# Turning the residual and h by transposing DMAs from SP in the gradient steps of a two-layer kernel

## The chip, the cores and the metric

One core of a Trainium2 chip runs the whole program in one launch. The metric is the device time of an execution in microseconds. The kernel before took 1155.49 us (median of three runs, 1155.14 to 1156.67). The engines are TensorE (PE, with its weight loads PEld), VectorE (DVE), ScalarE (ACT), GpSimd (POOL) and SyncE (SP, which here only issues DMAs).

## The reference, cut to what matters

The program computes four blocks: an attention with a local convolution, a feed-forward part in simulated FP4, a block that trains a small gated network on its own keys and values, and a mixture of eight experts. The change is in the third. There k, q and v (4096 tokens of 128 numbers) come from a projection. Three matrices, gate and val (128 by 512) and proj (512 by 128), are trained on them for two steps:

```
def loss_fn(p):
    h = jax.nn.swish(k_ttt @ p['gate']) * (k_ttt @ p['val'])
    pred = h @ p['proj']
    return jnp.mean((pred - v_ttt) ** 2)
for _ in range(TTT_STEPS):          # 2
    grads = jax.grad(loss_fn)(theta)
    theta = {kk: _muon_update(theta[kk], grads[kk]) for kk in theta}
```

`_muon_update` orthogonalises a gradient by five Newton-Schulz iterations and takes 0.1 of it from the matrix. All is in float32.

## The kernel before, in words

Each engine has a program of its own, written out by hand; semaphores ("signals" in the code, each with a counter that an instruction raises) order them. Nothing is planned by a scheduler. An engine works through its program in order: an instruction that waits holds up all behind it on that engine.

A gradient step (stage) treats the 4096 tokens as 32 tiles of 128, in eight groups of four. For each group the turned k (features by tokens, `kT_l`) and the k rows (tokens by features, `k_l`) are loaded from DRAM into one of two slots each. SP issues these loads in `load_k` (lines 888 to 892): it waits until `b` of the last tile in the slot is done, issues turned k, waits until `gV` of that tile is done, issues the k rows. TensorE awaits both together (`group_loaded`, line 1912).

For a tile n TensorE makes a (`hidden_a`, turned k by gate), b (`hidden_b`, turned k by val), the prediction (`predict`, four products with the turned h as weights), dh (`grad_hidden`, the turned residual by the turned proj), and three gradients that add up in PSUM over all tiles: gP (`grad_proj`, residual and h), gG (`grad_gate`, k rows and da), gV (`grad_val`, k rows and db). ScalarE makes the sigmoid of a. VectorE makes s, h, the slopes u, w and m, the residual dp (prediction less v), and from dh the two products da and db.

Two operands have to be turned from tokens by features to features by tokens. The residual is turned on TensorE (`turn_residual`, line 1878, a product with the identity) and copied out of PSUM by ScalarE (`residual_turned`, line 1520). h is turned by a DMA: POOL copies it apart into its two 16-bit halves (`split`, line 1186), ScalarE issues a transposing DMA (`turn_halves`, line 1500), which turns 128 by 128 blocks of 16-bit numbers, and ScalarE joins the halves (`halves_joined`, line 1508). Only the h of tiles 0 and 1 are turned on TensorE.

TensorE runs two tiles ahead with a and b. Its step n (`tile_`, line 1891) is, in this order:

```
hidden_a(n+2); grad_gate(n-1); predict(n); grad_val(n-1)
turn_residual(n); hidden_b(n+2); grad_hidden(n); grad_proj(n)
```

At the start of a group the wait for the loads stands in front of `hidden_a(n+2)`. The first two tiles and the last six are written out, those between are a loop of three times eight (`by_tiles`, line 520, for the other engines). Between the two stages lie the Newton-Schulz iterations, and SP fills a DRAM buffer for a later stage (`fill_rows`).

Of the kernel before, what the change touches and what calls it, by code (L numbers as in the profile page):

```python
# [10 lines left out]
U16 = mybir.dt.uint16  # L11
# [4 lines left out]
P = 128  # L16
# [19 lines left out]
def build(nc, L0_attn_x, L0_attn_W_pe, L0_attn_b_pe, L0_attn_stt_energy, L0_attn_W_fc, L0_attn_gamma,  # L36
# [18 lines left out]
    with ExitStack() as ctx:  # L55
# [145 lines left out]
        def band_rows(b, g):  # L201
# [159 lines left out]
        t_m = view(o7, 2, HID)  # L361
        GR = view(o7 + 2 * HID, 3, HID)
        GT = view(o7 + 5 * HID, 3, HC, P)
        junk = view(o7 + 8 * HID, HID)
        o7 += 9 * HID
# [11 lines left out]
              ("a", "sig", "s", "b", "h", "hT_mm", "hT", "pred", "dp", "dpT_mm", "dpT", "dh", "u", "w", "m", "da", "db", "gP", "gG", "gV")}  # L377
        h_split = gate_mm.again(NT)
        h_turned = k_saved[0].again(NB // 2)
# [120 lines left out]
        pair_in = [band_saved[q].again(NB) for q in range(NQ)]  # L500
        last_in = [x_in[0].again(1), x_in[1].again(1), band_in[3].again(HG * NB), first_in.again(N_FIRST),
                   k_load[0].again(NB * STEPS), k_load[1].again(NB * STEPS), q_load[0].again(NB // 2), q_load[1].again(NB // 2)]
# [17 lines left out]
        def by_tiles(engine, body):  # L520


            body(0, 0)
            body(1, 1)
            with engine.Fori(0, 3) as i:
                for c in range(2, 10):
                    body(8 * i + c, c)
            for n in range(26, NT):
                body(n, n)


# [281 lines left out]
        def _(sp):  # L813
# [73 lines left out]
            for r in range(STEPS):  # L887
                def load_k(g, s):
                    sp.wait_ge(tt["b"].sem, tt["b"].at(r * NT + (g - 1) * TPB))
                    sp.dma_start(kT_l[:, s, :], kT_dram[bass.ds(g, 1)].rearrange("g p t -> (g p) t")).then_inc(k_load[s].sem, k_load[s].unit)  # L890
                    sp.wait_ge(tt["gV"].sem, tt["gV"].at(r * NT + (g - 1) * TPB))
                    sp.dma_start(k_l[:, s].rearrange("p c d -> p (c d)"), k_dram[bass.ds(g, 1)].rearrange("g p t -> (g p) t")).then_inc(k_load[s].sem, k_load[s].unit)
                if r:
                    for g in range(NB):
                        load_k(g, g % 2)
                        if g == 1:
                            fill_rows()
                else:
# [84 lines left out]
        def _(pool):  # L983
# [225 lines left out]
            bias_added(6)  # L1209
            bias_added(7)  # L1210
# [36 lines left out]
        def _(act):  # L1247
# [245 lines left out]
            for r in range(STEPS):  # L1493
# [1262 lines left out]
```

## Time and profile before

| | us |
|---|---|
| profiled execution | 1155.08 |
| its span, first to last instruction | 1153.3 |
| TensorE busy (share of the span) | 979.9 (85%) |
| VectorE busy | 818.2 (71%) |
| ScalarE busy | 528.5 (46%) |
| POOL busy | 483.8 (42%) |
| granted TensorE clock, mean over the span | 0.945 of full |

Busy shares are means over all stages. The two gradient stages lie between 385 and 594 us and between 617 and 826 us. The chain that ended last says which engine's work set the time; a group of instructions is listed by its line, and all of TensorE's products in the gradient stages share one line, that of the helper `mm` (1835), so they are told apart by their operands: `ttt_gate_w` is a, `ttt_val_w` is b, `ttt_proj_w` the prediction, `ttt_proj_wT` dh, and products of `arena` alone are the three gradients.

### The profile page before, as it was taken

Reading aid. Unit: us, or ns where it says so; the run is one execution under the profiler, and the core shown is the slowest. Engines: PE = TensorE matmul, PEld = TensorE weight load, DVE = VectorE, ACT = ScalarE, POOL = GpSimd, SP = SyncE. Lnnn points to the kernel's source line nnn. Section 1 sums busy time; section 2 is a strip of 40 time slices with the busy share of each in tenths; the row PEclk is TensorE's granted clock in tenths of the full one; section 3 lists DMA queues with packets and bytes.
Section 4 is the critical chain, followed back from the end, with each engine's and each line's share of the span. In section 5 each row is a group of like instructions: output and inputs, shape, how many; then the busy total and the mean of one; then the engine's idle time right before and its main releaser. Section 6 shows DMA issues by size and latency. Waiting matters only on the chain.

```text
span 1153.3 us, 16731 instructions
## 1 busy us (share of the span) xinstructions
PE 979.9 (85%) x5022; PEld 617.7 (54%) x5022; DVE 818.2 (71%) x1915; ACT 528.5 (46%) x977; POOL 483.8 (42%) x479
## 2 busy tenths in 40 slices
PE   3699864589876899999999999999999962999991
PEld 1366554367634445545456454545567641777771
DVE  7689998998879777777767777777658882333315
ACT  3799975665566423333323233333223330555541
POOL 7688884566436111111300111113204774355552
PEclk9799997699989999999999999999999985999996
DMA  5487772000003323222246322222431224435327
GB/s 165 146 264 224 240 231 66 0 1 1 1 19 140 116 56 63 61 58 64 64 164 243 62 64 55 64 57 53 137 129 54 66 84 120 130 102 142 108 82 252
DMA packets 125957, 119.62 MB, mean 104 GB/s; under 512 B 72172, under 2 KB 98175, under 8 KB 125377
## 3 DMA queue, kind: packets, MB, share of 16 engines
q1 hardware_dynamic: 56417, 92.25, 24.7%
q10 hardware_dynamic: 64800, 17.93, 7.9%
q0 software_dynamic: 4672, 8.61, 2.3%
q8 instruction: 32, 0.52, 0.2%
q14 instruction: 36, 0.29, 0.1%
HBM read 52.80 MB, written 51.09 MB: 90 GB/s over the span
## 4 chain that ended last, share of the span: by engine, by line
PE 56%; DVE 14%; ACT 9%; issue 8%; POOL 7%; DMA 3%; ACTq 2%; SPq 1%; POOLq 0%; DVEq 0%
PE banks L1835 50%; POOL expert_in_scratch L1216 2%; ACTq L1505 1%; PE banks L1882 1%; POOL arena L1194 1%; DVE arena L775 1%; POOL arena L1083 1%; PE banks L1824 1%; ACT arena L1278 1%; DVE arena L781 1%; POOL arena L758 1%; ACT arena L1498 1%; DVE arena L2359 1%; POOL arena L1072 1%; ACT arena L1438 1%
## 5 line engine op out<-in xcount | busy, mean ns | idle before, releaser
L1835 PE MATMUL banks<-arena 128*128 128x128 f32 (+3 forms) x1480 | 380.7, 395 | 3.1 <-DVE arena L2391 1.6
L1835 PEld LDWEIGHTS banks<-arena 128*128 128x128 f32 (+1 forms) x1480 | 205.7, 189 | 106.2 <-issue 87.4
L1194 POOL COPY arena<-arena 128x1024 uint16<-128x1024 uint16 x60 | 62.4, 1040 | 343.3 <-DVE arena L2359 343.3
L1498 ACT ACTIVATE arena<-banks 128x512 f32<-128x512 f32 x64 | 38.2, 597 | 176.6 <-PE banks L1835 134.5
L2352 DVE TENSOR_TENSOR arena<-banks,arena 128x512 f32<-128x512 f32 x64 | 44.3, 691 | 90.2 <-ACT arena L1498 90.0
L1242 POOL DMA_INDIRECT pair_rows_scratch<-arena x70 | 71.5, 1021 | 78.2 <-ACT arena L1603 61.2
L1835 PEld LDWEIGHTS banks<-ttt_proj_w,arena 128*128 128x128 f32 x512 | 67.1, 191 | 31.6 <-issue 30.7
L1511 ACT ACTIVATE arena<-arena 128x1024 uint16<-128x1024 uint16 x60 | 80.8, 1346 | 1.5 <-DMA arena<-arena 1.3
L1216 POOL DMA_INDIRECT expert_in_scratch<-arena,put_at x64 | 62.7, 979 | 23.4 <-issue 18.6
L1662 PE MATMUL banks<-arena 128*32 128x64 f32 (+1 forms) x1024 | 61.5, 223 | 12.1 <-DVE arena L2172 12.0
L1662 PEld LDWEIGHTS banks<-arena 128*32 128x32 f32 x1024 | 58.9, 113 | 20.4 <-DVE arena L2172 17.7
L1835 PE MATMUL banks<-ttt_proj_w,arena 128*128 128x128 f32 x512 | 67.7, 275 | 1.5 <-issue 0.8
L1835 PE MATMUL banks<-ttt_proj_wT,arena 128*128 128x512 f32 x128 | 65.8, 595 | 1.5 <-ACT arena L1524 1.5
L1835 PE MATMUL banks<-ttt_gate_w,arena 128*128 128x512 f32 x128 | 65.5, 594 | 0.7 <-issue 0.7
L1835 PE MATMUL banks<-ttt_val_w,arena 128*128 128x512 f32 x128 | 65.4, 595 | 0.3
L2653 DVE TENSOR_TENSOR arena<-banks,b_b 128x512 f32<-128x512 f32 x16 | 11.1, 692 | 73.3 <-PE banks L1835 61.9
L1524 ACT ACTIVATE arena<-banks 128x128 f32<-128x128 f32 x64 | 17.7, 277 | 93.6 <-PE banks L1882 93.6
L2391 DVE TENSOR_TENSOR arena<-banks,arena 128x512 f32<-128x512 f32 x64 | 44.2, 691 | 18.2 <-PE banks L1835 18.2
L1613 ACT ACTIVATE arena<-banks,b_s 128x512 f32<-128x512 f32 (+1 forms) x96 | 52.4, 596 | 8.0 <-PE banks L1835 6.9
L1603 ACT ACTIVATE arena<-arena 128x128 f32<-128x128 f32 x80 | 26.0, 391 | 64.8 <-DVE arena L2653 59.2
L1648 PE MATMUL banks<-arena,w_dyn 128*128 128x512 f32 x64 | 36.8, 659 | 18.8 <-ACT arena L1269 8.4
L1590 ACT ACTIVATE arena<-banks 128x512 f32<-128x512 f32 x32 | 19.1, 597 | 60.3 <-PE banks L1835 60.3
(361 smaller groups left out, 2079.7 us busy)
## 6 DMA issues: line engine op xcount, KB each, us to landing
band_scratch<-arena SPq DMA_DIRECT2D x32, 512.0 KB, 3.3
arena<-band_scratch SPq DMA_DIRECT2D x128, 128.0 KB, 3.2
arena<-expert_in_scratch SPq DMA_DIRECT2D x14, 589.5 KB
expert_in_scratch<-arena SPq DMA_DIRECT2D x4, 1244.5 KB
expert_in_scratch<-arena SPq DMA_DIRECT2D x5, 982.5 KB
arena<-kT_scratch SPq DMA_DIRECT2D x16, 256.0 KB, 2.6
arena<-k_scratch SPq DMA_DIRECT2D x16, 256.0 KB, 2.6
pair_rows_scratch<-arena SPq DMA_DIRECT2D x2, 2048.0 KB
```

What stands on the lines that cost most here:

```text
L1194: pool.tensor_copy(h_halves[:, c % 2, :].bitcast(U16).rearrange("p (u k) -> p u k", u=2), t_h[:, c % 4, :].bitcast(U16).rearrange("p (k u) ...
L1216: pool.indirect_dma_start(out=buf_dram, out_offset=bass.IndirectOffsetOnAxis(ap=put_at[:, a:a + 1], axis=0), in_=XR[:, a // TOPK, :], in_o ...
L1242: pool.indirect_dma_start(out=to, out_offset=bass.IndirectOffsetOnAxis(ap=y_at[0:r, s, j:j + 1], axis=0), in_=yo[0:r, q, j % 4, :], in_off ...
L1498: nc.scalar.activation(t_sig[:, q, :], bank[0][:], ACT.Sigmoid).then_inc(tt["sig"].sem, tt["sig"].unit)
L1511: nc.scalar.activation(hT[:, c % 2, :].bitcast(U16).rearrange("p (k u) -> p u k", u=2), hT_halves[:, c % 2, :].bitcast(U16).rearrange("p ( ...
L1603: nc.scalar.activation(yo[0:r, q, j % 4, :], yo[0:r, q, j % 4, :], ACT.Copy, scale=y_gate[0:r, s, j:j + 1]).then_inc(y_scaled.sem, y_scale ...
L1613: nc.scalar.activation(hE[:, c, at:at + w], bank[2 + z % 3][:, 0:w], ACT.Gelu_apprx_tanh, bias=b1_s[:, s, c:c + 1]).then_inc(ex["gelu"].se ...
L1648: nc.tensor.matmul(bank[DYN[g % 2]][:], w_dyn[:, g, :], ciT[:, b % 2, :], start=True, stop=True)
L1662: m = nc.tensor.matmul(bank[ACC[b % 2]][rows_, t0:t1], ci_diag[:, b % 2, g, i].rearrange("p j d -> p (j d)"), band[:, n % NBAND, BL + i * ...
L1835: return nc.tensor.matmul(out_, lhsT, rhs, start=start, stop=stop)
L2352: TT(t_s[:, c % 4, :], bank[0][:], t_sig[:, c % 2, :], ALU.mult).then_inc(tt["s"].sem, tt["s"].unit)
L2391: TT(t_da[:, q, :], bank[4][:], t_m[:, q, :], ALU.mult).then_inc(tt["da"].sem, tt["da"].unit)
```

## The change

The residual is turned by the same transposing DMA as h. POOL copies the residual of tile n and the h of tile n+2 apart, side by side into one buffer of 640 columns; the DMA is issued by SP, no longer by ScalarE; ScalarE joins the residual (`residual_joined`), then h (`hidden_joined`). Only the residual of tile 31 is still turned on TensorE, and its transfer for tile 30 holds the residual alone.

TensorE's step n becomes:

```
hidden_a(n+2); grad_gate(n-2); predict(n); grad_val(n-2)
hidden_b(n+2); grad_proj(n-1); grad_hidden(n-1)
```

so dh of a tile comes one step later, and gP ahead of it; gG and gV follow one step later too, with the last ones behind the loop. m gets four buffers in place of two. Turned k and the k rows get a counter each: TensorE awaits turned k ahead of `hidden_a`, the k rows ahead of the group's first `grad_gate`.

In SP's program groups 0 and 1 are loaded ahead of the stage. Then SP goes through the tiles in its own loop: for each it issues the transposing DMA, and behind those of tiles 5, 9, 13, 17, 21 and 25 the loads of groups 2 to 7. The loops of all engines now begin at tile 3.

The diff, without the places of buffers in memory, the shifts of counters that reuse semaphores, and POOL's other work (memsets and bias additions), which moves by one tile:

```
@@ -375,8 +376,13 @@
       ("a", "sig", "s", "b", "h", "hT_mm", "hT", "pred", "dp", "dpT_mm", "dpT", "dh", "u", "w", "m", "da", "db", "gP", "gG", "gV")}
+kr_load = [band_saved[s].again(NB) for s in range(2)]
 h_split = gate_mm.again(NT)
-h_turned = k_saved[0].again(NB // 2)
+h_turned = [k_saved[q].again(NB // 2) for q in range(2)]
+
+def turned_at(r, n, c, ahead=1):
+    q = c % 2
+    return h_turned[q].at(r * ((NT - q) // 2) + ahead) + (n - q) * (h_turned[q].unit // 2)
 k_load = [signal(f"k_load{s}", 16) for s in range(2)]
@@ -517,17 +523,23 @@
 
-def by_tiles(engine, body):
-
-
-    body(0, 0)
-    body(1, 1)
+def by_steps(engine, body):
+
+    for n in range(3):
+        body(n, n)
     with engine.Fori(0, 3) as i:
-        for c in range(2, 10):
+        for c in range(3, 11):
             body(8 * i + c, c)
-    for n in range(26, NT):
+    for n in range(27, NT):
         body(n, n)
 
+def by_columns(halves, q):
+
+    h, dp = halves[:, q, 0:HID], halves[:, q, HID:]
+    return tuple(x.bitcast(U16).rearrange("p (u k) -> p u k", u=2) for x in (h, dp))
+
+def by_words(x):
+    return x.bitcast(U16).rearrange("p (k u) -> p u k", u=2)
 
@@ -887,20 +899,33 @@
     sp.wait_ge(tt["b"].sem, tt["b"].at(r * NT + (g - 1) * TPB))
+    sp.sem_inc(waited.sem, 1)
     sp.dma_start(kT_l[:, s, :], kT_dram[bass.ds(g, 1)].rearrange("g p t -> (g p) t")).then_inc(k_load[s].sem, k_load[s].unit)
     sp.wait_ge(tt["gV"].sem, tt["gV"].at(r * NT + (g - 1) * TPB))
-    sp.dma_start(k_l[:, s].rearrange("p c d -> p (c d)"), k_dram[bass.ds(g, 1)].rearrange("g p t -> (g p) t")).then_inc(k_load[s].sem, k_load[s].unit)
+    sp.sem_inc(waited.sem, 1)
+    sp.dma_start(k_l[:, s].rearrange("p c d -> p (c d)"), k_dram[bass.ds(g, 1)].rearrange("g p t -> (g p) t")).then_inc(kr_load[s].sem, kr_load[s].unit)
+
+def turn_halves(n, c):
+    sp.wait_ge(h_split.sem, h_split.at(r * (NT - 1) + n + 1))
+    sp.sem_inc(waited.sem, 1)
+    sp.wait_ge(tt["hT"].sem, tt["hT"].at(r * NT + n + 1))
+    sp.sem_inc(waited.sem, 1)
+    at = HID if isinstance(n, int) and n == NT - 2 else 0
+    sp.dma_start_transpose(hT_halves[:, c % 2, at:].bitcast(U16).rearrange("p (b t) -> p b t", t=P),
+                           h_halves[:, c % 2, at:].bitcast(U16)).then_inc(h_turned[c % 2].sem, h_turned[c % 2].unit)
+
+def tile_(n, c):
+    if isinstance(n, int) and n == NT - 1:
+        return
+    turn_halves(n, c)
+    if c in (5, 9) and not (isinstance(n, int) and n > 5):
+        g = c // TPB + 1
+        load_k(g + 2 * loop[0], g % 2)
 if r:
-    for g in range(NB):
-        load_k(g, g % 2)
-        if g == 1:
-            fill_rows()
+    load_k(0, 0)
+    load_k(1, 1)
+    fill_rows()
 else:
-    def saved_k(g):
-        sp.wait_ge(kT_saved[g % 2].sem, kT_saved[g % 2].at(g // 2 + 1))
-        sp.wait_ge(k_saved[g % 2].sem, k_saved[g % 2].at(g // 2 + 1))
-        load_k(g, g % 2)
-
     for g in range(NB + 1):
@@ -909,12 +934,22 @@
             sp.wait_ge(kqT_mm.sem, kqT_mm.at(4))
-            saved_k(0)
-            saved_k(1)
-    for g in range(2, NB):
-        saved_k(g)
+            for g_ in range(2):
+                sp.wait_ge(kT_saved[g_].sem, kT_saved[g_].at(1))
+                sp.wait_ge(k_saved[g_].sem, k_saved[g_].at(1))
+                load_k(g_, g_)
     for s in range(2):
-        sp.wait_ge(qT_saved[s].sem, qT_saved[s].at(NB // 2))
+        for saved in (kT_saved, k_saved, qT_saved):
+            sp.wait_ge(saved[s].sem, saved[s].at(NB // 2))
+loop = [None]
+for n in range(3):
+    tile_(n, n)
+with sp.Fori(0, 3) as i:
+    loop[0] = i
+    for c in range(3, 11):
+        tile_(8 * i + c, c)
+for n in range(27, NT):
+    tile_(n, n)
 
@@ -1168,34 +1203,41 @@
...
 for r in range(STEPS):
     def split(n, c):
-        if isinstance(n, int) and n < 2:
+        if isinstance(n, int) and n == NT - 1:
+            between_tiles(r, n)
             return
-        N, turned_ = r * NT + n, r * (NT - 2) + n - 2
-        pool.wait_ge(h_turned.sem, h_turned.at(turned_ + 1 - 2))
+        N, q = r * NT + n, c % 2
+        h_cols, dp_cols = by_columns(h_halves, q)
+        pool.wait_ge(h_turned[q].sem, turned_at(r, n, c, 0))
         pool.sem_inc(waited.sem, 1)
-        pool.wait_ge(tt["h"].sem, tt["h"].at(N + 1))
+        pool.wait_ge(tt["dp"].sem, tt["dp"].at(N + 1))
         pool.sem_inc(waited.sem, 1)
-        pool.tensor_copy(h_halves[:, c % 2, :].bitcast(U16).rearrange("p (u k) -> p u k", u=2),
-                         t_h[:, c % 4, :].bitcast(U16).rearrange("p (k u) -> p u k", u=2)).then_inc(h_split.sem, h_split.unit)
+        dp_split = pool.tensor_copy(dp_cols, by_words(t_dp[:, q, :]))
+        if isinstance(n, int) and n == NT - 2:
+            dp_split.then_inc(h_split.sem, h_split.unit)
+        else:
+            pool.wait_ge(tt["h"].sem, tt["h"].at(N + 3))
+            pool.sem_inc(waited.sem, 1)
+            pool.tensor_copy(h_cols, by_words(t_h[:, (c + 2) % 4, :])).then_inc(h_split.sem, h_split.unit)
         if isinstance(n, int):
             between_tiles(r, n)
-    by_tiles(pool, split)
+    by_steps(pool, split)
     if r == 0:
@@ -1497,19 +1539,14 @@
 
-def turn_halves(n, c):
-    act.wait_ge(h_split.sem, h_split.at(r * (NT - 2) + n - 1))
-    act.sem_inc(waited.sem, 1)
-    act.wait_ge(tt["hT"].sem, tt["hT"].at(r * NT + n + 1 - 2))
-    act.sem_inc(waited.sem, 1)
-    act.dma_start_transpose(hT_halves[:, c % 2, :].bitcast(U16).rearrange("p (b t) -> p b t", t=P),
-                            h_halves[:, c % 2, :].bitcast(U16)).then_inc(h_turned.sem, h_turned.unit)
-
-def halves_joined(n, c):
-    act.wait_ge(h_turned.sem, h_turned.at(r * (NT - 2) + n - 1))
+def residual_joined(n, c):
+    act.wait_ge(h_turned[c % 2].sem, turned_at(r, n, c))
+    act.wait_ge(tt["dh"].sem, tt["dh"].at(r * NT + n + 1 - 2))
+    nc.scalar.activation(by_words(t_dpT[:, c % 2, :]), by_columns(hT_halves, c % 2)[1], ACT.Copy).then_inc(tt["dpT"].sem, tt["dpT"].unit)
+
+def hidden_joined(n, c):
     act.wait_ge(tt["pred"].sem, tt["pred"].at(r * NT + n + 1 - 2))
-    nc.scalar.activation(hT[:, c % 2, :].bitcast(U16).rearrange("p (k u) -> p u k", u=2),
-                         hT_halves[:, c % 2, :].bitcast(U16).rearrange("p (u k) -> p u k", u=2), ACT.Copy).then_inc(tt["hT"].sem, tt["hT"].unit)
+    nc.scalar.activation(by_words(hT[:, c % 2, :]), by_columns(hT_halves, c % 2)[0], ACT.Copy).then_inc(tt["hT"].sem, tt["hT"].unit)
 
@@ -1519,30 +1556,27 @@
     N, q = r * NT + n, c % 2
-    act.wait_ge(tt["dpT_mm"].sem, tt["dpT_mm"].at(N + 1))
+    act.wait_ge(tt["dpT_mm"].sem, tt["dpT_mm"].at(r + 1))
     act.wait_ge(tt["dh"].sem, tt["dh"].at(N + 1 - 2))
     nc.scalar.activation(t_dpT[:, q, :], bank[3][:, P:2 * P], ACT.Copy).then_inc(tt["dpT"].sem, tt["dpT"].unit)
 
 def tile_(n, c):
-    if isinstance(n, int) and n == 0:
-        residual_turned(n, c)
-        sigmoid(n + 2, c + 2)
-        return
-    turn = not (isinstance(n, int) and n == NT - 1)
-    if turn:
-        turn_halves(n + 1, c + 1)
+    first, last = (isinstance(n, int) and n == x for x in (0, NT - 1))
     if not (isinstance(n, int) and n >= NT - 2):
         sigmoid(n + 2, c + 2)
-    residual_turned(n, c)
-    if turn:
-        halves_joined(n + 1, c + 1)
+    if not first:
+        residual_joined(n - 1, c - 1)
+        if last:
+            residual_turned(n, c)
+        else:
+            hidden_joined(n + 1, c + 1)
 sigmoid(0, 0)
 if r:
     proj_turned(r)
 sigmoid(1, 1)
 first_turned(0)
 first_turned(1)
-by_tiles(act, tile_)
+by_steps(act, tile_)
 nc.scalar.activation(gsm[:, 10, 0:1], ones[:, 0:1], ACT.Sqrt)
@@ -1849,6 +1883,8 @@
 s, j = slot(c)
+if j == 0:
+    rows_loaded(n, c)
 pe.wait_ge(tt["da"].sem, tt["da"].at(r * NT + n + 1))
@@ -1890,31 +1926,42 @@
     ahead = not (isinstance(n, int) and n >= NT - 2)
+    early = isinstance(n, int) and n < 2
     if isinstance(n, int) and n == 0:
         predict(n, c)
         first_transposes(1)
-        turn_residual(n, c)
         hidden_a(n + 2, c + 2)
-    else:
-        if ahead:
-            if (c + 2) % TPB == 0:
-                group_loaded(n + 2, c + 2)
-            hidden_a(n + 2, c + 2)
-        grad_gate(n - 1, c - 1)
-        predict(n, c)
-        grad_val(n - 1, c - 1)
-        turn_residual(n, c)
+        hidden_b(n + 2, c + 2)
+        return
+    if ahead:
+        if (c + 2) % TPB == 0:
+            group_loaded(n + 2, c + 2)
+        hidden_a(n + 2, c + 2)
+    if not early:
+        grad_gate(n - 2, c - 2)
+    predict(n, c)
+    if not early:
+        grad_val(n - 2, c - 2)
     if ahead:
         hidden_b(n + 2, c + 2)
-    grad_hidden(n, c)
-    grad_proj(n, c)
+    if isinstance(n, int) and n == NT - 1:
+        turn_residual(n, c)
+    grad_proj(n - 1, c - 1)
+    grad_hidden(n - 1, c - 1)
 
 def group_loaded(n, c):
     s = (c // TPB) % 2
     if isinstance(n, int):
-        pe.wait_ge(k_load[s].sem, k_load[s].at(NB * r + 2 * (n // (2 * TPB)) + 2))
+        pe.wait_ge(k_load[s].sem, k_load[s].at(NB // 2 * r + n // (2 * TPB) + 1))
     else:
-        pe.wait_ge(k_load[s].sem, k_load[s].at(NB * r + 2 * (c // (2 * TPB)) + 2 + loop_i(n, c) * 2))
+        pe.wait_ge(k_load[s].sem, k_load[s].at(NB // 2 * r + c // (2 * TPB) + 1 + loop_i(n, c)))
+
+def rows_loaded(n, c):
+    s = (c // TPB) % 2
+    if isinstance(n, int):
+        pe.wait_ge(kr_load[s].sem, kr_load[s].at(NB // 2 * r + n // (2 * TPB) + 1))
+    else:
+        pe.wait_ge(kr_load[s].sem, kr_load[s].at(NB // 2 * r + c // (2 * TPB) + 1 + loop_i(n, c)))
 
@@ -1937,15 +1984,19 @@
     pe.wait_ge(ns["pT"].sem, ns["pT"].at(r))
-tile_(0, 0)
-tile_(1, 1)
 iteration = [None]
+for n in range(3):
+    tile_(n, n)
 with pe.Fori(0, 3) as i:
     iteration[0] = i
-    for c in range(2, 10):
+    for c in range(3, 11):
         tile_(8 * i + c, c)
-for n in range(26, NT):
+for n in range(27, NT):
     tile_(n, n)
+grad_gate(NT - 2, NT - 2)
+grad_hidden(NT - 1, NT - 1)
+grad_proj(NT - 1, NT - 1)
+grad_val(NT - 2, NT - 2)
 grad_gate(NT - 1, NT - 1)
@@ -2375,8 +2426,8 @@
 dve.wait_ge(tt["b"].sem, tt["b"].at(N + 1))
-dve.wait_ge(tt["da"].sem, tt["da"].at(N + 1 - 2))
-TT(t_m[:, c % 2, :], t_w, bank[1 + c % 2][:], ALU.mult).then_inc(tt["m"].sem, tt["m"].unit)
+dve.wait_ge(tt["da"].sem, tt["da"].at(N - 3))
+TT(t_m[:, c % 4, :], t_w, bank[1 + c % 2][:], ALU.mult).then_inc(tt["m"].sem, tt["m"].unit)
 
@@ -2388,7 +2439,7 @@
 dve.wait_ge(tt["m"].sem, tt["m"].at(N + 1))
-TT(t_da[:, q, :], bank[4][:], t_m[:, q, :], ALU.mult).then_inc(tt["da"].sem, tt["da"].unit)
+TT(t_da[:, q, :], bank[4][:], t_m[:, c % 4, :], ALU.mult).then_inc(tt["da"].sem, tt["da"].unit)
 dve.wait_ge(tt["gV"].sem, tt["gV"].at(N - 1))
@@ -2396,7 +2447,6 @@
 hidden_of(2, 2)
-gradients_of(0, 0)
 slope_u(1, 1)
@@ -2413,7 +2463,7 @@
     hidden_of(n + 2, c + 2)
-gradients_of(n, c)
+gradients_of(n - 1, c - 1)
 if ahead:
@@ -2424,7 +2474,8 @@
 slope_m(0, 0)
-by_tiles(dve, tile_)
+by_steps(dve, tile_)
+gradients_of(NT - 1, NT - 1)
 
```

## Rows read from the trace of the kernel before

**Rows 1.** The page, part 4: the chain that ended last, by engine.
```profile
PE 56%; DVE 14%; ACT 9%; issue 8%; POOL 7%; DMA 3%; ACTq 2%; SPq 1%; POOLq 0%; DVEq 0%
```

**Rows 2.** Busy times of both gradient stages; columns: stretch, engines (instructions), clock, DMA.
```profile
385.00:595.00 210.00, 205.09 (x686) 102.15 (x687) 152.78 (x259) 70.56 (x103) 37.07 (x38) 1.00 0.27 59
617.00:827.00 210.00, 205.70 (x692) 102.70 (x691) 154.05 (x261) 69.67 (x102) 41.01 (x38) 1.00 0.28 63
```

**Rows 3.** Timeline, TensorE in one steady step: start, duration, engine, line, operation.
```profile
436.92 1.02 PE L1835 MATMUL banks<-ttt_gate_w,arena 128*128 128x512 f32 x2
...
438.63 1.05 PE L1835 MATMUL banks<-ttt_proj_w,arena 128*128 128x128 f32 x8
...
439.52 1.02 PE L1835 MATMUL banks<-arena 128*128 128x512 f32 x2
...
440.46 0.33 PE L1882 MATMUL banks<-ident,arena 128*128 128x128 f32 x1
...
440.63 1.02 PE L1835 MATMUL banks<-ttt_val_w,arena 128*128 128x512 f32 x2
...
441.49 1.02 PE L1835 MATMUL banks<-ttt_proj_wT,arena 128*128 128x512 f32 x2
...
443.21 1.02 PE L1835 MATMUL banks<-ttt_gate_w,arena 128*128 128x512 f32 x2
```

**Rows 4.** Timeline of the same step, three instructions of other engines.
```profile
441.69 0.69 DVE L2359 TENSOR_TENSOR arena<-arena,banks 128x512 f32<-128x512 f32 x1
...
442.55 1.04 POOL L1194 COPY arena<-arena 128x1024 uint16<-128x1024 uint16 x1 [5.25 <-DVE arena L2359]
...
443.76 1.25 ACTq L1505 DMA_TRANSPOSE arena<-arena  x1
```

**Rows 5.** Timeline at the end of the first gradient stage.
```profile
580.26 1.02 PE L1835 MATMUL banks<-ttt_proj_wT,arena 128*128 128x512 f32 x2
...
582.07 0.30 PEld L1835 LDWEIGHTS banks<-arena 128*128 128x128 f32 x2 [0.76 <-DVE arena L2391]
...
583.03 1.05 PE L1835 MATMUL banks<-ttt_proj_w,arena 128*128 128x128 f32 x8
...
585.59 1.36 ACT L1511 ACTIVATE arena<-arena 128x1024 uint16<-128x1024 uint16 x1 [0.22 <-DMA arena<-arena]
```

**Rows 6.** Lines 1505 (transposing transfers) and 890 (loads of turned k).
```profile
L1505 ACTq DMA_TRANSPOSE arena<-arena x60: 1247/1249/2204, 396.5 to 814.5; - x60
...
DMA to landing us min/median/max: 3.0/3.1/4.2
...
L890 SPq DMA_DIRECT2D arena<-kT_scratch x16: 319/320/365, 370.4 to 762.3; - x16
...
DMA to landing us min/median/max: 2.4/2.6/3.7
```

**Rows 7.** Two waits of TensorE in earlier stages (timeline), granted clock beside (busy times).
```profile
165.72 0.53 PE L1662 MATMUL banks<-arena 128*32 128x64 f32 x3 [3.98 <-DVE arena L2172]
...
166.00:167.00 1.00, 1.00 (x13) 1.00 (x11) 1.00 (x2) 0.00 (x0) 1.00 (x2) 0.50 0.00 0
...
169.00:170.00 1.00, 1.00 (x22) 1.00 (x20) 1.00 (x2) 0.00 (x0) 0.87 (x1) 1.00 0.96 287
...
220.31 0.76 PE L1731 MATMUL banks<-wguT,arena 128*128 128x352 f32 x2
...
226.26 1.21 PE L1731 MATMUL banks<-wguT,arena 128*128 128x352 f32 x2 [4.61 <-ACT arena L1391]
```

**Rows 8.** Timeline, TensorE: A(6) and A(31) of the first and second gradient stage.
```profile
418.04 1.02 PE L1835 MATMUL banks<-ttt_gate_w,arena 128*128 128x512 f32 x2
...
575.75 1.02 PE L1835 MATMUL banks<-ttt_gate_w,arena 128*128 128x512 f32 x2
...
649.81 1.02 PE L1835 MATMUL banks<-ttt_gate_w,arena 128*128 128x512 f32 x2
...
807.72 1.02 PE L1835 MATMUL banks<-ttt_gate_w,arena 128*128 128x512 f32 x2
```

More of the change, by code:

```diff
@@ L350, in build @@
         t_w = view(4 * L + 7 * HID, HID)
-        h_halves = view(4 * L + 8 * HID, 2, HID)
-        hT_halves = view(4 * L + 10 * HID, 2, HID)
-        assert 4 * L + 12 * HID <= 2 * T // P * D
+        h_halves = view(4 * L + 8 * HID, 2, HID + D)
+        assert 4 * L + 8 * HID + 2 * (HID + D) <= 2 * T // P * D
         hT = view(VN_END, 2, HID)
@@ L360, in build @@
         o7 = VN_END + 10 * HID + 4 * D
[L361 to L365, printed above, removed]
+        hT_halves = view(o7, 2, HID + D)
+        o7 += 2 * (HID + D)
+        GR = view(o7, 3, HID)
+        GT = view(o7 + 3 * HID, 3, HC, P)
+        junk = view(o7 + 6 * HID, HID)
+        t_m = view(o7 + 3 * HID, 4, HID)
+        o7 += 7 * HID
         nsQ, nsM, nsC = (view(o7 + i * 3 * P, 3, P) for i in range(3))
@@ L499, in build @@
         NQ = 4
-        pair_in = [band_saved[q].again(NB) for q in range(NQ)]
+        pair_in = [kr_load[0].again(NB // 2 * STEPS), kr_load[1].again(NB // 2 * STEPS), band_saved[2].again(NB), band_saved[3].again(NB)]
         last_in = [x_in[0].again(1), x_in[1].again(1), band_in[3].again(HG * NB), first_in.again(N_FIRST),
-                   k_load[0].again(NB * STEPS), k_load[1].again(NB * STEPS), q_load[0].again(NB // 2), q_load[1].again(NB // 2)]
+                   k_load[0].again(NB // 2 * STEPS), k_load[1].again(NB // 2 * STEPS), q_load[0].again(NB // 2), q_load[1].again(NB // 2)]
         x_summed = x1_ready.again(NB)
@@ L1170, in between_tiles @@
                 if r == 0:
-                    if n == 26:
+                    if n == 27:
                         pool.memset(fill[:, 0:10, :], 0.0).then_inc(fill_made.sem, fill_made.unit)
-                    elif n == 27:
+                    elif n == 28:
                         pool.memset(fill[:, 10:FR, :], 0.0).then_inc(fill_made.sem, fill_made.unit)
-                    elif n == 28:
+                    elif n == 29:
                         pool.wait_ge(fill_made.sem, fill_made.at(2))
@@ L1179, in between_tiles @@
                         pool.tensor_scalar(kI[:], ident[:], NS_K, None, ALU.mult).then_inc(ns["ident"].sem, ns["ident"].unit)
-                    elif n == 29:
+                    elif n == 30:
                         pool.memset(zeros, 0.0).then_inc(fill_made.sem, fill_made.unit)
-                elif n >= 26:
-                    bias_added(n - 26)
+                elif n >= 27:
+                    bias_added(n - 27)
             for r in range(STEPS):
                 def split(n, c):
-                    if isinstance(n, int) and n < 2:
+                    if isinstance(n, int) and n == NT - 1:
+                        between_tiles(r, n)
                         return
-                    N, turned_ = r * NT + n, r * (NT - 2) + n - 2
-                    pool.wait_ge(h_turned.sem, h_turned.at(turned_ + 1 - 2))
+                    N, q = r * NT + n, c % 2
+                    h_cols, dp_cols = by_columns(h_halves, q)
+                    pool.wait_ge(h_turned[q].sem, turned_at(r, n, c, 0))
                     pool.sem_inc(waited.sem, 1)
-                    pool.wait_ge(tt["h"].sem, tt["h"].at(N + 1))
+                    pool.wait_ge(tt["dp"].sem, tt["dp"].at(N + 1))
                     pool.sem_inc(waited.sem, 1)
-                    pool.tensor_copy(h_halves[:, c % 2, :].bitcast(U16).rearrange("p (u k) -> p u k", u=2),
-                                     t_h[:, c % 4, :].bitcast(U16).rearrange("p (k u) -> p u k", u=2)).then_inc(h_split.sem, h_split.unit)
+                    dp_split = pool.tensor_copy(dp_cols, by_words(t_dp[:, q, :]))
[5 more added lines that the diff above has]
+                        pool.tensor_copy(h_cols, by_words(t_h[:, (c + 2) % 4, :])).then_inc(h_split.sem, h_split.unit)
                     if isinstance(n, int):
                         between_tiles(r, n)
-                by_tiles(pool, split)
+                by_steps(pool, split)
                 if r == 0:
@@ L1208, in _ @@
                     pool.tensor_tensor(out=router_x[:], in0=router_x[:], in1=router_b[:].unsqueeze(1).to_broadcast([P, NT, NE]), op=ALU.add).then_inc(rt["lx"].sem, rt["lx"].unit)
-            bias_added(6)
-            bias_added(7)
+            for g in range(5, NB):
+                bias_added(g)
             pool.wait_ge(ns["upd"].sem, ns["upd"].at(3 * STEPS))
```

## The prediction, made before the result was known

> **What bounds the kernel now.** I read the page's chain first: TensorE carries 56% of it [rows 1]. Only the two gradient stages are touched, so next the busy times of those two stretches: TensorE 205.1 and 205.7 of 210 us, granted clock 1.00 in both, VectorE 153, POOL 37 to 41 [rows 2]. The stages are TensorE back to back. The timeline of one steady step [rows 3] gives the prices. The step is 6.29 us, 436.92 to 443.21. A 512-column product takes 0.86 (dh and gP, 441.49 to 443.21, are two). There are six in a step: A (turned k by gate weights), B (turned k by value weights), the gradients gG, gV and gP, and dh. The prediction takes 0.89 (438.63 to 439.52). TensorE's own turn of the residual takes 0.17 (440.46 to 440.63), and gV ahead of it 0.94, 0.08 more than the others. 6 x 0.86 + 0.89 = 6.05; with the turn 6.29. Nothing else is on the path: the other engines' part of the turn of h [rows 4] ends in time, because h(n+2) made in step n is wanted only in step n+2. I write A(n) for the product that starts tile n; step n starts with A(n+2).
>
> The profiled execution took 1155.08 us (span 1153.3, 1.8 around it), 0.4 below the median 1155.49; the sum is made on it.
>
> **The change, part by part.**
>
> *Turn of the residual off TensorE.* 62 of 64 turns go, 0.24 us each: 6.29 becomes 6.05 where TensorE stays the bound.
>
> *dh moved one step later, after gP.* The old order is dh, gP, A, gG of the same tile: 2.58 us between dh's start and gG's. The new one is dh, A, gG: 1.72 us. gG needs da, which VectorE makes from dh. The end of the old stage shows that very distance, since there only gP lies between: dh starts at 580.26, the weight load for gG is released by VectorE at 582.07, and the prediction behind gG starts at 583.03 [rows 5], so gG started at 583.03 - 0.86 = 582.17, 1.91 after dh. The bubble is 1.91 - 1.72 = 0.19. A step becomes 6.24, not 6.05; four fifths of the gain is taken back. It vanishes in a step where A itself waits.
>
> *The residual through POOL, SP's queue and ScalarE.* In step coordinates (A starts at 0, bubble included) B starts at 3.66. h(n+2) is ready 1.06 + 0.69 later (start of B to start of the product on VectorE, and that product), POOL starts after 0.17 and takes 1.04, the issue follows after 0.17 [rows 3, 4]: 6.79. POOL's new small copy (a quarter of 1.04, some 0.3; bounds 0.25 and 1.04) lies between dp at 3.3 and h at 5.4 and is hidden. The transposing transfer lands 3.1 after its issue (3.0 to 4.2 [rows 6]). It now carries ten blocks for eight: 3.1 to 3.9. ScalarE's join of h took 1.36 and waited for that DMA [rows 5]; that of the residual is a quarter of it and some fixed cost, 0.34 to 0.5. So the turned residual is there at 10.2 to 11.2, at worst 11.5; dh(n) wants it at 6.24 + 5.38 = 11.62. Hidden, with at worst nothing to spare; each 0.1 us beyond that would cost about 4 us in all. hT follows 1.36 later, near 12.5, and is wanted at 14.4. Sigmoid gains, as ScalarE no longer issues (1.25 ahead of it [rows 4]); that wait is off the path.
>
> *Loads of turned k on SP.* This is the step that decides. SP's program now loads group g+1's turned k behind the turn of tile 5, 9, 13, ...: the load for tiles 8 to 11 comes after turn(5). turn(5) waits for POOL's copy of h(7), so for B(7), which is in step 5. TensorE wants the group at A(8), the first instruction of step 6. Every instruction behind A(8) waits too (TensorE is in order): gG, predict, all. From the start of B(7): 1.06 + 0.69 + 0.17 + 1.04 + 0.17 to SP's issue of turn(5); that issue holds the engine, 1.25 on ScalarE's queue for eight blocks [rows 6], 1.56 for ten; 0.10 of waits; the load, 2.6 from issue to landing [rows 6]; 0.10 to TensorE. Sum 7.49. TensorE has B, gP, dh to do meanwhile, 2.58. Stall 4.9 us. Bounds: issue 0.32 as SP's plain loads take and landing 2.4 gives 3.5; issue 2.10 and landing 3.7, the most in the rows (the transfer ahead of it in its queue may hold it), gives 6.5. I take 4.9, the median rows. Old SP had no such wait: it loaded turned k as soon as b of the group's last tile was done, two steps or more ahead.
>
> The Trainium skill (Advanced Engine Details and Errata, X-Bar Transpose (TRN2)) says that transposing transfers are as fast as plain ones. By that rule the issue would be 0.32 for 1.56, and the sum 12 x 1.24 = 15 us lower, 1214. The rows differ, 1.25 against 0.32 to issue 256 KB and 3.1 against 2.6 to land, so the rows decide.
>
> *Clock.* A TensorE that has been idle for 3.98 us (to 165.72) stands at 0.50 of its clock, 1.2 of 2.4 GHz, in the us from 166 and is back at 1.00 by 169; after 4.61 us idle (to 226.26) the same pair of products shows 1.21 us that showed 0.76 at full clock [rows 7]. The first stretch holds about 2.9 us of matmuls, of which half is lost, 1.45; I take 1.6. A stall of 4.9 is as long, so I add 1.6 per stall (bounds 0, and 3.4 if two stretches follow each other).
>
> *The rest at nothing.* k rows awaited apart: first asked for in step 10, loaded in step 6. The wait of that load for gV(3) is over at 3.7 of step 5, before turn(5). Four buffers for m: no instruction. gP ahead: same products. POOL's memsets and bias additions shift by one tile and stay in its idle time, 170 of 210 us [rows 2]; without that cover a step would end later by one of them, a few us in all.
>
> **The sum.** Per stage, A(6) to A(31), 25 steps: before 575.75 - 418.04 = 157.7, and 807.72 - 649.81 = 157.9 [rows 8]. After: 25 x 6.05 = 151.25; bubbles in the 19 steps that don't stall, 3.6; six stalls (A(8), 12, 16, 20, 24, 28) of 4.9 + 1.6 = 39.0. 193.9, so +36.1 a stage. The ends: the first dh no longer stands in step 0, and A(6) comes some 3.7 us earlier (four products of 0.86 are put off and the first waits go with them); at the end those four come back with two more waits on da, 4.7 later. +1.0 a stage, bounds -3 and +4. 2 x 37.1 = 74. 1155 + 74 = **1229 us**.
>
> **Rivals.**
> 1. *The clock does not fall.* The same stalls at full clock: 12 x 1.6 less, 1210. Against it: the rows show it fall after 3.98 and 4.61. For it: the matmuls around these gaps are dense, there they weren't.
> 2. *Turned k lands last of a crowded queue.* It stands in SP's queue behind the transposing transfer; stall 6.5 for 4.9: 12 x 1.6 more, 1248. For it: landings up to 3.7 in the rows; against: a queue busy for a small share of the stage.
> 3. *The turned residual is late in each step.* If the transfer of ten blocks lands 1 us after my worst case, the 38 steps that don't stall pay 1 us each, and the total goes to about 1265. Against: the median landing leaves 0.5 us or more.
> 4. *The other side: turned k is there when TensorE asks.* The place is the same, A(8) and its five fellows. It decides at 2.58 us: if from B's start to landing no more than that passes, or the load does not in truth stand behind the turn, no stall and no slow clock remain, and the sum is 2 x (25 x 6.24 - 157.8 + 1) = -2, 1153; without the bubble too 1144. Against it: POOL's copy, the issue and the landing alone are 1.04 + 1.25 + 2.6.
> 5. *The change doesn't take the turns off TensorE's path.* Then 6.29 stays and the stalls come on top: 50 x 0.05 more than forecast, 2 us; it can't be told from the forecast.
>
> **How the numbers follow.** Forecast (with 5) 0.60, at 1229; rival 1 0.13; rival 2 0.14; rival 3 0.06; rival 4 0.07. The low end of the stall (3.5) with no fall of the clock is 1229 - 12 x 3.0 = 1193; the high end with both stretches is near 1270. I cut the upper tail where less than one in ten is left: 1194 to 1258. Below 0.2% (2.3 us) no change can be told. Rival 4 with the bubble (1153) is at that edge; it splits into 0.04 faster and 0.03 the same; slower 0.93.
>
> **What would show it.** Right: in the waits, TensorE's products on gate weights wait for the DMA from the k scratch twelve times, 3.5 to 6.5 us each; the chain shows 25 us and a gap in turn; the granted clock falls in both stages, where it was 1.00; steps between the stalls are 6.2 us; the group of the residual's transposes has 2 instead of 64. Wrong: if A(8) starts within 1 us of dh(4)'s end, the step on SP's loads is wrong; if steps without a load are longer than 6.5, it is rival 3; if they are 6.05, the bubble was wrong. The forecast fails as a whole if no wait of TensorE on a load is found.

## The result and the profile after

The changed kernel takes 1244.13 us (median of four runs, 1242.88 to 1245.83) against 1155.32: a ratio of 1.0763, with a 95% interval from 1.0743 to 1.0782. It is slower by 89 us; 1229 was forecast, with a range from 1194 to 1258. Its profiled execution took 1244.93 us with a span of 1243.2, 89.9 more than before.

The chain by engine, from the page of the changed kernel, to be laid beside [rows 1]:

```profile
PE 54%; DVE 15%; issue 8%; ACT 7%; DMA 6%; POOL 6%; SPq 2%; DVEq 0%; POOLq 0%; ACTq 0%
```

TensorE's share fell from 56% to 54% and that of DMA rose from 3% to 6%; ScalarE's queue, which issued the turns before, is gone and SP's has doubled.

The busy times of both gradient stages, which now last 250 us and more (columns as in [rows 2]):

```profile
385.00:640.00 255.00, 216.78 (x648) 106.25 (x649) 154.46 (x257) 74.17 (x100) 58.48 (x69) 0.93 0.26 56
664.00:918.00 254.00, 216.73 (x661) 106.64 (x659) 156.45 (x261) 74.55 (x103) 62.45 (x69) 0.94 0.27 60
```

TensorE is busy for 217 us of each, 12 more than in [rows 2], though it has 31 turns less to do in each; and the granted clock, 1.00 before, is 0.93 and 0.94. The waits of the changed kernel (engine, line, what it waited for; total, times, longest) say for what:

```profile
POOL arena L1231 <- DVE arena L2435: 307.7, 62, 22.1
...
ACT arena L1545 <- DMA arena<-arena: 123.1, 50, 4.5
...
PE banks L1869 <- DMA arena<-kT_scratch: 60.6, 12, 5.2
...
PEld banks L1869 <- DVE arena L2442: 39.0, 46, 1.6
```

The third line is the news: TensorE's products wait for the load of turned k twelve times, 60.6 us in all, 5.0 each. The other lines are POOL and ScalarE waiting for residuals, idle time of engines that do not set the step, and 46 weight loads that wait for da (VectorE, line 2442), to which I come back.

The chain in order of time through the first of the twelve, A(8) (start, duration, what):

```profile
428.91 0.65 DVE arena L2410
...
429.75 1.01 POOL arena L1237
...
430.98 1.34 SPq L914
...
432.73 2.79 DMA arena<-kT_scratch
...
435.64 1.22 PE banks L1869
```

and TensorE's timeline ahead of it, with B(7), gP(4) and dh(4):

```profile
427.79 1.02 PE L1869 MATMUL banks<-ttt_val_w,arena 128*128 128x512 f32 x2
428.64 1.02 PE L1869 MATMUL banks<-arena 128*128 128x512 f32 x2
429.50 1.02 PE L1869 MATMUL banks<-ttt_proj_wT,arena 128*128 128x512 f32 x2
```

From B(7)'s start at 427.79 to A(8) at 435.64 are 7.85 us: 1.08 to VectorE's h, 0.67 and 0.17 to POOL, 1.04 for its copy, 0.23 to SP, 1.34 for the issue of turn(5), 0.41 to the issue of the load, 2.79 for the load, 0.12 to TensorE. B, gP and dh fill 2.57 of them, at 0.86 from one start to the next. The stall is 5.28; the waits above count from the modelled end of dh and so show 0.16 less.

What follows it, on TensorE, A(8) to A(9):

```profile
435.64 2.07 PE L1869 MATMUL banks<-ttt_gate_w,arena 128*128 128x512 f32 x2 [5.12 <-DMA arena<-kT_scratch]
...
437.50 1.92 PE L1869 MATMUL banks<-arena 128*128 128x512 f32 x2
...
439.21 1.51 PE L1869 MATMUL banks<-ttt_proj_w,arena 128*128 128x128 f32 x8
...
440.56 1.02 PE L1869 MATMUL banks<-arena 128*128 128x512 f32 x2
...
443.99 1.02 PE L1869 MATMUL banks<-ttt_gate_w,arena 128*128 128x512 f32 x2
```

and the busy times with the clock (the third column from the right; 0.50 is 1.2 of 2.4 GHz) of three microseconds in that stretch:

```profile
435.00:436.00 1.00, 0.36 (x1) 0.36 (x2) 0.00 (x0) 0.00 (x0) 0.00 (x0) 0.50 0.65 248
439.00:440.00 1.00, 1.00 (x5) 0.79 (x4) 0.07 (x1) 0.91 (x1) 0.00 (x0) 0.50 0.00 0
441.00:442.00 1.00, 1.00 (x4) 0.52 (x3) 0.96 (x3) 0.00 (x0) 0.66 (x1) 1.00 0.00 0
```

A(8) and gG take 1.7 to 1.9 us each to the next start where 0.86 is usual; from 441 the clock is full again. The step has 8.35 us instead of 6.05.

One step that has no load in it, with the instructions around the bubble:

```profile
449.37 1.02 PE L1869 MATMUL banks<-ttt_proj_wT,arena 128*128 128x512 f32 x2
...
450.23 1.02 PE L1869 MATMUL banks<-ttt_gate_w,arena 128*128 128x512 f32 x2
...
450.43 0.69 DVE L2442 TENSOR_TENSOR arena<-banks,arena 128x512 f32<-128x512 f32 x1 [1.02 <-PE banks L1869]
...
451.18 1.12 PE L1869 MATMUL banks<-arena 128*128 128x512 f32 x2
...
454.21 0.50 ACT L1545 ACTIVATE arena<-arena 128x256 uint16<-128x256 uint16 x1 [2.33 <-DMA arena<-arena]
...
455.61 1.02 PE L1869 MATMUL banks<-ttt_proj_wT,arena 128*128 128x512 f32 x2
...
456.46 1.02 PE L1869 MATMUL banks<-ttt_gate_w,arena 128*128 128x512 f32 x2
```

dh at 449.37, A at 450.23, gG not at 451.09 but at 451.18 or after, with its weight load waiting for da; the step from A(10) to A(11) is 456.46 - 450.23 = 6.23 us. The residual's join (ScalarE, 454.21) ends at 454.71, 0.9 before dh at 455.61.

The transposing transfers on SP (line 914) and the loads of turned k (line 903), for [rows 6]:

```profile
L914 SPq DMA_TRANSPOSE arena<-arena x62: 1170/1336/1492, 398.3 to 904.1; - x62
...
DMA to landing us min/median/max: 2.3/3.4/5.1
...
L903 SPq DMA_DIRECT2D arena<-kT_scratch x16: 328/352/383, 370.6 to 870.5; - x16
...
DMA to landing us min/median/max: 2.6/2.8/4.1
```

Line 914 holds SP for 1.34 us and lands after 3.4; the loads take 0.35 and land after 2.8. A transposing transfer moves 320 KB here, a load 256. The Trainium skill (Advanced Engine Details and Errata, X-Bar Transpose (TRN2)) has transposing transfers as fast as plain ones; as in [rows 6] that fails for the issue, 1.34 us against 0.35, while the landings, 3.4 us against 2.8 for a quarter more bytes, decide nothing.

### The profile page after: what moved, and what is told of

It reads as the page before. It is cut to its first block, busy times and chain, and to the rows that moved or that the text cites. A ratio compares the mean times of both kernels' runs of the same rounds, so it can differ in the third digit from the quotient of the medians.

```text
span 1243.2 us, 16779 instructions
## 1 busy us (share of the span) xinstructions
PE 1005.6 (81%) x4960; PEld 627.9 (51%) x4960; DVE 824.4 (66%) x1915; ACT 538.0 (43%) x977; POOL 527.3 (42%) x541
## 4 chain that ended last, share of the span: by engine, by line
PE 54%; DVE 15%; issue 8%; ACT 7%; DMA 6%; POOL 6%; SPq 2%; DVEq 0%; POOLq 0%; ACTq 0%
PE banks L1869 49%; DMA arena<-kT_scratch 3%; POOL expert_in_scratch L1258 2%; SPq L914 1%; POOL arena L1237 1%; DVE arena L2416 1%; DMA arena<-band_scratch 1%; DVE arena L787 1%; PE banks L1858 1%; DVE arena L2410 1%; DMA arena<-arena 1%; DVE arena L793 1%; DMA band_scratch<-arena 1%; POOL arena L770 1%; DVE arena L2190 1%
## 5 line engine op out<-in xcount | busy, mean ns | idle before, releaser
L1869 PE MATMUL banks<-arena 128*128 128x128 f32 (+3 forms) x1480 | 395.0, 406 | 8.4 <-DVE arena L2442 6.4
L1231 POOL COPY arena<-arena 128x256 uint16<-128x256 uint16 x62 | 42.2, 681 | 307.7 <-DVE arena L2435 307.7
L1540 ACT ACTIVATE arena<-banks 128x512 f32<-128x512 f32 x64 | 38.2, 597 | 218.4 <-PE banks L1869 211.0
L1869 PE MATMUL banks<-ttt_gate_w,arena 128*128 128x512 f32 x128 | 78.9, 702 | 61.3 <-DMA arena<-kT_scratch 60.6
L1869 PEld LDWEIGHTS banks<-ttt_proj_w,arena 128*128 128x128 f32 x512 | 72.9, 205 | 37.6 <-issue 36.7
L1545 ACT ACTIVATE arena<-arena 128x256 uint16<-128x256 uint16 x62 | 30.5, 492 | 123.1 <-DMA arena<-arena 123.1
L1869 PE MATMUL banks<-ttt_proj_w,arena 128*128 128x128 f32 x512 | 72.2, 287 | 1.5 <-issue 0.8
L1869 PEld LDWEIGHTS banks<-ttt_gate_w,arena 128*128 128x128 f32 x128 | 25.2, 212 | 95.1 <-issue 93.6
```

What stands on the lines that cost most here:

```text
L1231: dp_split = pool.tensor_copy(dp_cols, by_words(t_dp[:, q, :]))
L1540: nc.scalar.activation(t_sig[:, q, :], bank[0][:], ACT.Sigmoid).then_inc(tt["sig"].sem, tt["sig"].unit)
L1545: nc.scalar.activation(by_words(t_dpT[:, c % 2, :]), by_columns(hT_halves, c % 2)[1], ACT.Copy).then_inc(tt["dpT"].sem, tt["dpT"].unit)
L1869: return nc.tensor.matmul(out_, lhsT, rhs, start=start, stop=stop)
```

## The experiments

All were compared with the kernel before on the same chip. I call the stretch from A(6) to A(31) the 25 steps; it is 157.7 and 157.9 us before [rows 8], 200.7 and 200.0 after.

**1. The loads ahead of the turn.** One order in SP's program is turned round:

```
-                    turn_halves(n, c)
                     if c in (5, 9) and not (isinstance(n, int) and n > 5):
                         g = c // TPB + 1
                         load_k(g + 2 * loop[0], g % 2)
+                    turn_halves(n, c)
```

> The changed kernel with one order turned round in SP's program: the loads of the next group stand ahead of the turn of tiles 5, 9, 13, ..., not behind it. Theory (the load queued behind a turn that waits for the step before makes the 12 stalls, and these make the slow clock): TensorE waits for no load, the clock is 1.00 in both stages, steps are 6.24 throughout, so 12 x (11.45 + 8.24 - 2 x 6.24 = 7.2) = 86 us less than 1244: 1158 (1154 to 1162), no measurable gain on the kernel before, as the bubble of 0.19 stays. Rival (the new route of the residual, or its transfers meeting the loads, costs by itself, wherever the load stands): only the 1.4 us that the turn's issue holds SP goes, 12 x 1.4 = 17 less, 1227, and steps without a load stay longer.

Measured: 1159.18 us, ratio 1.0031 (1.0019 to 1.0044). 85 us came back from this order alone. SP's timeline around the first load (start, duration, engine, line):

```profile
421.55 1.35 SPq L914 DMA_TRANSPOSE arena<-arena  x1
423.31 0.38 SPq L903 DMA_DIRECT2D arena<-kT_scratch  x1
425.89 0.34 SPq L906 DMA_DIRECT2D arena<-k_scratch  x1
428.75 7.62 SPq L914 DMA_TRANSPOSE arena<-arena  x2
```

The load is issued at 423.31, 1.8 us behind the issue of turn(4) and over 5 ahead of the issue of turn(5) at 428.75. SP's wait for gV, which now stands ahead of turn(5), is over by 425.89 and delays nothing. Busy times and clock of both stages:

```profile
385.00:595.00 210.00, 201.75 (x646) 98.59 (x645) 153.59 (x257) 73.91 (x99) 58.50 (x69) 1.00 0.33 68
617.00:827.00 210.00, 202.47 (x652) 99.54 (x651) 154.06 (x258) 75.10 (x101) 62.44 (x69) 1.00 0.34 77
```

The clock is 1.00 and no wait of TensorE on a load is left. The 25 steps take 158.5 and 157.4, as long as before: of the 6 us a stage that the turn gave back on TensorE the bubble takes 4.75 (25 x 0.19), and single longer steps (7.37, 7.01 and 7.01) the rest. The bubble stands in the waits with 46 weight loads:

```profile
PEld banks L1869 <- DVE arena L2442: 39.1, 46, 1.6
```

39.1 us is the idle time of the weight loads, most of it under a running product; 0.19 a step is what the products lose. The rival is refuted: the new route of the residual costs nothing in the steady steps. The 4 us by which this kernel is longer than the kernel before (the interval leaves out 1) lie at the ends of the stages: 4.75 and 4.27 us more behind A(31), 2.9 and 2.3 less ahead of A(6).

**2. Loads ahead, and the prediction before the gate gradient.** Beside the edit above:

```
-                    if not early:
-                        grad_gate(n - 2, c - 2)
                     predict(n, c)
                     if not early:
+                        grad_gate(n - 2, c - 2)
                         grad_val(n - 2, c - 2)
```

> As the kernel with the loads ahead, and TensorE makes the prediction before the gate gradient: dh, A, predict, gG, so 0.86 + 0.86 + 0.89 = 2.61 us lie between dh and gG, more than the 1.91 that VectorE's da needs. Theory (the bubble of 0.19 is the wait on da): steps of 6.05, 50 x 0.19 = 9.5 us less than with the loads ahead alone, 1148 (1145 to 1152), faster than before. Rival (with the bubble gone the turned residual is the next to be late: issue at 6.6, landing 3.4 and join 0.5 make 10.5 in the step where dh wants it at 10.4): steps stay between 6.15 and 6.24 and the time at 1154 to 1158.

Measured: 1144.97 us, ratio 0.9907 (0.9892 to 0.9921): 10 us faster than the kernel before, and 14 less than experiment 1, where 9.5 were expected. TensorE in a step:

```profile
513.22 1.02 PE L1869 MATMUL banks<-ttt_gate_w,arena 128*128 128x512 f32 x2
...
514.08 1.05 PE L1869 MATMUL banks<-ttt_proj_w,arena 128*128 128x128 f32 x8
...
514.97 1.88 PE L1869 MATMUL banks<-arena 128*128 128x512 f32 x4
...
518.41 1.02 PE L1869 MATMUL banks<-ttt_proj_wT,arena 128*128 128x512 f32 x2
...
519.26 1.02 PE L1869 MATMUL banks<-ttt_gate_w,arena 128*128 128x512 f32 x2
```

A, the prediction, gG with gV (one line, 1.72 to B at 516.69), B, gP, dh, and the next A 6.04 after the first. The 25 steps take 151.08 in both stages, 25 x 6.04; of the 46 waits of weight loads on da two are left, 3.2 us. The bubble was the distance from dh to gG. That more came back than 9.5 is because the longer steps of experiment 1 (6.30 to 7.37) are 6.04 here too. The rival, a residual that is late next, did not come: weight loads wait for its join, 54 times, but none of the 25 steps is longer for it.

**3. The prediction before the gate gradient alone.** The second edit without the first.

> The changed kernel with the prediction before the gate gradient alone; the loads stay behind the turns. Theory: stalls and slow clock stay, the 38 steps without a stall lose 0.19 each: 1237 (1233 to 1240). If the stall is measured from B as the sum had it, it keeps its 5 us, as B stands in the same place of the step. Rival (the stall's end is what sets every step and the bubble is hidden in it): 1244, unchanged.

Measured: 1231.23 us, ratio 1.0671 (1.0646 to 1.0695), 13 less than the changed kernel, where 7 were expected, and below the expected 1233 to 1240. The waits of TensorE on the load:

```profile
PE banks L1869 <- DMA arena<-kT_scratch: 60.0, 12, 5.3
```

Twelve as before, 60.0 us. In the profiled executions the 50 steps are 13.6 us shorter. The 24 steady steps, now 6.04, give 5.2 and the twelve with a stall 2.9: together 8.1 where 7 were expected. The step from A(6) to A(7) gives 2.1 (7.36 and 6.77 became 6.04), and the twelve steps behind a stall 3.4. These are the steps with the slow clock. They take 7.5 to 9.1 us here and 7.6 to 9.0 in the changed kernel, but fewer of the long ones came: in the second stage three of over 8.3 there, none here. Why fewer came is not shown.

**4. The stall filled with products.** Five products without use (they write the bank that A overwrites) ahead of each wait for groups 2 to 7:

```
                         if (c + 2) % TPB == 0:
+                            if c > 2:
+                                pe.wait_ge(tt["s"].sem, tt["s"].at(r * NT + n + 2))
+                                for _ in range(5):
+                                    mm(bank[0][:], ident[:], Wg_[:])
                             group_loaded(n + 2, c + 2)
```

> The changed kernel with five products without use (identity by gate weights into the bank that A overwrites next, 0.86 us each, 4.3 in all) ahead of each of the 12 waits for turned k. Theory (the idle 5 us let the clock fall and the steps behind pay 2.1 us on the mean): the load lands when it did, TensorE is busy meanwhile, the clock stays at 1.00, the steps behind the stall are 6.05 to 6.1: 12 x 2.1 = 25 less, 1219 (1214 to 1224). Rival (the steps behind a stall are long because ScalarE and VectorE have to catch up): the time stays within 5 us of 1244.

Measured: 1220.96 us, ratio 1.0578 (1.0555 to 1.0600), 23 less than the changed kernel. TensorE around A(12):

```profile
457.91 4.46 PE L1869 MATMUL banks<-ttt_gate_w,ident 128*128 128x512 f32 x10
...
462.43 1.13 PE L1869 MATMUL banks<-ttt_gate_w,arena 128*128 128x512 f32 x2
...
463.39 1.02 PE L1869 MATMUL banks<-arena 128*128 128x512 f32 x2
...
468.57 0.59 PE L1869 MATMUL banks<-ttt_gate_w,arena 128*128 128x512 f32 x1
```

The five stand from 457.91, A(12) starts at 462.43 in place of an idle TensorE, and A(13) follows 6.14 later; in the changed kernel such steps take 7.6 to 9.0. Clock of two stretches that hold the twelve waits:

```profile
385.00:590.00 205.00, 195.62 (x604) 94.27 (x602) 133.47 (x223) 61.59 (x83) 47.02 (x54) 1.00 0.28 57
640.00:879.00 239.00, 227.68 (x735) 112.75 (x733) 155.25 (x267) 74.30 (x106) 59.66 (x67) 1.00 0.32 77
```

1.00 in both, with the same work done behind the same late loads. So the long steps behind a stall are the slow clock, and not ScalarE or VectorE catching up.

**5. dh before the projection gradient, in the faster variant.** One part of the change undone: gP stands behind dh again.

```
-                    grad_proj(n - 1, c - 1)
                     grad_hidden(n - 1, c - 1)
+                    grad_proj(n - 1, c - 1)
```

> The faster variant (loads ahead of the turns, prediction before the gate gradient) with the projection gradient put back behind dh, as in the kernel before. It measures how much the turned residual has to spare. Theory (the residual's way through POOL, SP, the transfer and ScalarE takes 7.1 us from the start of B to the end of its join, and gP ahead of dh gives it the 0.86 it lacks): a step can't be shorter than 7.1 + 0.1 - 0.86 = 6.3, so 50 x 0.27 = 13 more than 1145: 1158 (1154 to 1162). Rival (the residual has time to spare and gP ahead is without effect): steps stay 6.04 and the time 1145.

Measured: 1158.1 us, ratio 1.0014 (0.9997 to 1.0031): the 13 us are lost. The waits of TensorE's weight loads on the residual's join (line 1545), here and then in the variant of experiment 2:

```profile
PEld banks L1869 <- ACT arena L1545: 50.1, 57, 2.7
```

```profile
PEld banks L1869 <- ACT arena L1545: 21.5, 54, 1.9
```

50.1 us for 21.5. The steps are not all 6.3, as I had it: the 25 take 155.8 and 155.5, 6.22 on the mean, many of them 6.04 and 6.35 in turn. Another 4.1 and 1.5 us are lost in the first steps of the two stages: dh(0) waits 1.86 and 1.68 us there, 1.02 and 0.81 in experiment 2, and the granted clock, 1.00 there in experiment 2, is 0.50 from 402 to 408 and from 637 to 640. The size is right, its place only for the most part, and part of it is clock. gP ahead of dh is worth 13 us here; in most steps of experiment 2 the join then ends 0.6 to 0.8 us ahead of dh.

## Why the prediction held, and what was off in it

*The loads of turned k.* The step that decided came out as worked: twelve waits at A(8), A(12), ..., A(28), of the size forecast, and with the one order turned round they and their consequences are gone (experiment 1). The terms: 1.34 us for the issue of ten blocks where I had scaled 1.25 to 1.56; 0.41 from there to the load's issue where I had 0.10 (the wait for b, the raising of a counter and two pieces of the load's own line stand between them in the chain); 2.79 for the load where the median of [rows 6] was 2.6. Stall 5.2 for 4.9 on the mean (steps with a stall take 11.45, less 6.24): 12 x 0.3 = 4 us of the miss. A misreading did no harm: the longest issue of [rows 6] is 2.20 us, where the upper bound of the stall took 2.10.

*The clock.* The right mechanism, mis-sized. I took 1.6 us a stall from two gaps of [rows 7]; the twelve steps behind the stalls take 8.24 on the mean, 2.19 more than 6.05. The half clock lasts between 3.0 and 5.9 us after A's start, 4.3 on the mean, shorter and longer stretches in turn: I had allowed for the long ones in the range and put none in the sum. 12 x 0.59 = 7 us, the largest part of the miss. Experiment 4 shows the whole term apart. The Trainium skill (TensorE: Matmul & The Clock Gate, HAM oscillation) tells of a matmul loop that waits for a DMA in every tile and starts every tile at the slow clock; the trace agrees: at all twelve waits the clock is at half from 0.2 us after A's start at the latest.

*The bubble.* 0.19 forecast, from a place of the old trace where the same distance happened to stand; 6.24 us a step measured, 6.04 where the distance is longer (experiments 2 and 3).

*The residual's route.* Hidden, as forecast, in all steady steps but one a stage: its join ends 0.9 us ahead of dh in the step shown. POOL's copy of it took 0.69 rather than 0.3, within the bounds, and covered. Experiment 5 shows how little would be left. The exception is the step from A(6) to A(7), 7.36 and 6.77 us, where I had a steady one, 2 us of the miss. The transfers issued at 417.42 and 694.50 landed after 5.1 and 4.5 us, beyond the 4.2 of [rows 6], so that dh waited for the join:

```profile
423.16 1.13 PE L1869 MATMUL banks<-ttt_proj_wT,arena 128*128 128x512 f32 x2 [0.70 <-ACT arena L1545]
```

In both a packet that fetches instructions fell into the transfer's time; the list of DMA queues from 417 to 423 shows it so (packets, megabytes, share of the engines):

```profile
q8 instruction: 1, 0.02, 1.0%
```

In experiments 1, 4 and 5 the same goes for every such transfer that landed after more than 4 us, nine in all (the steps of 7.37 and 7.01 in experiment 1 are among them); in experiments 2 and 3 none landed so late. Whether the packet is the cause was not tried.

*The ends.* +1.0 a stage forecast, +2.5 measured. What lies behind A(31), up to the next stage's A(0) or the end of the span, is 4.6 and 3.8 us longer (4.7 forecast), but A(6) comes only 1.1 and 2.3 us earlier, not 3.7. This step of the sum was wrong in its first half, 3 us in all. In the first stage 1.8 us of it is clock: the stage begins at 0.50, from 385 to 388, where the kernel before shows 1.00, and A(0) to A(1) takes 4.59 for 2.75; in experiment 1 that step takes 2.75 and A(6) comes 2.9 us earlier. Among the waits that the first steps now have are B(3) for VectorE's m, 1.6 us, and dh(0) for its turned residual, 1.0 and 0.8.

Loads 4, clock 7, ends 3, late residuals 2: 16 us, against 89.9 - 74.2 = 15.7 between the growth of the span and the sum.

*The rivals.* 1 (no fall of the clock) fell by the clock column, 2 (a load of 3.7) by 2.8, 3 (a late residual in each step) by experiment 1 and by the steps of 6.24, 4 (the load in time) by the twelve waits; its number, though, is what experiment 1 measures, 1159 for 1153, and its remark on the bubble is experiment 2 (1145 for 1144). 5 (the turns stay on TensorE's path) fell by the steps of 6.24, and of 6.04 in experiment 2, where 6.29 would have stayed.

## What to carry to other kernels

When an engine's queue takes over a second duty, read what each of its waits now stands in front of: a load whose own wait was long over was put behind a transfer that waits for the step before, and its consumer is the first instruction of the next step. The saving looked for was 0.24 us in a step of 6.29; one order in SP's program cost 85 us, and turned round it gave nothing until a second distance (dh to gG) was lengthened too. Price a stall of TensorE with the slow clock behind it: here 5.2 us of waiting cost 7.2 (2.2 for the clock, less the bubble of 0.2 that a waiting step does not have).

## What the runs showed of the hardware that I had not expected

The steps behind equal stalls are not equal: after 4.9 to 5.2 us of waiting the half clock held until 3.0 us after A's start in one step and 5.9 in another, so the price of such a stall ranged from 1.6 to 3.0 us in one execution. SP needs 0.41 us from the end of the turn's issue to the load's issue, with a wait, a counter and the load's address between; the kernel before had 0.04 between the end of a load's issue and the next issue, outside the loop and with other instructions between (594.61 + 0.32 to 594.97), so the loop's share of the 0.41 is not shown. POOL's copy of 256 16-bit numbers per partition takes 0.69 us in the steady steps and 1.04 for four times as many. The two copies of 62 that meet no instruction of VectorE take 0.40; the others run beside VectorE, whose product w (line 2423) takes 0.77 in a steady step and 0.69 where no copy meets it. Whether one slows the other was not tried.
